# A three-part language-model tower on one core: the place of the output projection and of one ScalarE decay inside a pass

**Trace summary.** The page is one execution under the profiler, slowest core; times in us unless marked ns, Lnnn a source line. Parts: engine busy times, 40 slices in busy tenths (PEclk is TensorE's granted clock), DMA queues, the critical chain, the costliest instruction groups (busy, mean ns, idle before and its releaser), DMA issues.

```text
span 1508.7 us, 14090 instructions
## 1 busy us (share of the span) xinstructions
PE 1208.2 (80%) x4136; PEld 554.7 (37%) x4136; DVE 1305.2 (87%) x1403; ACT 989.0 (66%) x1684; POOL 1153.4 (76%) x604
## 2 busy tenths in 40 slices
PE   4776796878868877788666788699998999899876
PEld 1322333324333343243233433244444544354344
DVE  2888888889888898889899999999788878878887
ACT  4786675766866767767466667666575567546556
POOL 6879789798796987978977265599669767978813
PEclk9899999899898998999988899999999899999978
DMA  5421021121210221202210122100000000010001
GB/s 80 154 85 59 22 94 70 68 79 41 95 60 29 84 71 67 77 21 96 81 52 22 42 63 79 44 25 0 1 1 1 1 1 1 0 32 10 1 1 43
DMA packets 22845, 69.85 MB, mean 46 GB/s; under 512 B 4296, under 2 KB 8464, under 8 KB 18576
## 3 DMA queue, kind: packets, MB, share of 16 engines
q1 hardware_dynamic: 22000, 67.38, 12.8%
q0 software_dynamic: 768, 1.57, 0.9%
HBM read 67.11 MB, written 1.84 MB: 46 GB/s over the span
## 4 chain that ended last, share of the span: by engine, by line
PE 29%; DVE 24%; POOL 16%; issue 15%; ACT 9%; POOLq 3%; DVEq 3%; ACTq 1%; DMA 0%
DVE hs L1182 4%; POOL dbu L515 4%; POOL dbu L474 4%; PE ps L1676 4%; DVE decay L1182 3%; DVE arena L1187 3%; POOL arena L482 3%; PE ps L1805 3%; PE ps L1806 2%; PE ps L1807 2%; PE ps L1809 2%; PE ps L1808 2%; PE ps L1651 2%; POOL decay L474 2%; POOLq L462 2%
## 5 line engine op out<-in xcount | busy, mean ns | idle before, releaser
L680 ACT ACTIVATE ps<-delta,tok_par 128x512 f32<-128x512 f32 x384 | 257.1, 685 | 141.2 <-DVE decay L1182 92.2
L515 POOL TENSOR_TENSOR dbu<-xdt,decay 128x512 f32<-128x512 f32 x192 | 251.2, 1321 | 91.1 <-ACT decay L956 89.9
L474 POOL TENSOR_TENSOR dbu<-xdt,arena 128x1536 f32<-128x1536 f32 x85 | 300.5, 3535 | 0.2 <-issue 0.2
L1676 PE MATMUL ps<-arena,ident 128*128 128x512 f32 x512 | 269.9, 653 | 1.9 <-DVE arena L1187 1.9
L1391 DVE TENSOR_TENSOR_SCAN hs<-ps,dbu 128x512 f32<-128x512 f32 x192 | 228.0, 1209 | 9.2 <-ACT ps L948 6.7
L956 ACT ACTIVATE decay<-ps,rmax 128x512 f32<-128x512 f32 x192 | 130.8, 682 | 100.0 <-PE ps L1809 95.5
L1670 PE MATMUL ps<-arena 128*128 128x512 bf16 x128 | 53.9, 421 | 163.7 <-DVE arena L1187 163.6
L948 ACT ACTIVATE ps<-delta,mix_par 128x512 f32<-128x512 f32 x192 | 131.8, 686 | 72.0 <-DVE hs L1391 68.1
L1182 DVE TENSOR_TENSOR_SCAN hs<-ps,dbu 128x512 f32<-128x512 f32 x129 | 148.9, 1204 | 12.2 <-ACT ps L680 11.7
L1182 DVE TENSOR_TENSOR_SCAN decay<-ps,dbu 128x512 f32<-128x512 f32 x129 | 148.9, 1203 | 9.3 <-ACT ps L680 7.4
L1676 PEld LDWEIGHTS ps<-arena,ident 128*128 128x128 f32 x512 | 103.8, 207 | 123.6 <-issue 114.1
(11 more groups left out here) (306 smaller groups left out, 2792.7 us busy)
## 6 DMA issues: line engine op xcount, KB each, us to landing
arena<-b_scratch SPq DMA_DIRECT2D x32, 1024.0 KB, 4.7
wstage<-in_mix_pieces SPq DMA_DIRECT2D x35, 384.0 KB, 3.2
arena<-in_mix_pieces SPq DMA_DIRECT2D x10, 768.0 KB, 4.4
wstage<-in_mix_pieces SPq DMA_DIRECT2D x6, 768.0 KB, 4.4
out<-h SPq DMA_DIRECT2D x4, 384.0 KB, 2.6
arena<-in_L_tok_in_proj_w SPq DMA_DIRECT2D x2, 576.0 KB, 5.4
xdt<-in_mix_pieces SPq DMA_DIRECT2D x1, 768.0 KB, 6.4
arena<-in_ffn_in SPq DMA_DIRECT2D x1, 768.0 KB, 5.6
```

Source lines behind the costliest of these rows:

```text
L474: g.tensor_tensor(dbu_slot(i), xdt_t, row.to_broadcast([P, NC, T]), ALU.mult).then_inc(s("dbu_done"), 1)
L515: g.tensor_tensor(dbu[:, u % 2, c, :], xdt_m[:, c, :], b_m[:, c, :], ALU.mult).then_inc(s("m_dbu_done"), 1)
L680: A(bank(decay_bank(n, c)), delta2[:, it % 2, c, :], ACT.Exp, scale=A_tok[:, it // SEQS, c, n:n + 1]).then_inc(s("decay_ready"), 1)
L1676: last = mm(bank(c), ident[:, :], prod[:, n % 2, c, :], start=False, stop=n == NS - 1)
```

**Starting point.**

| what | value |
|---|---|
| time, median of 3 runs | 1511.19 us (1509.32 to 1512.1) |
| profiled execution, its time | 1510.49 us |
| its span in the trace | 1508.7 us |
| TensorE busy | 1208.2 us (80%) |
| VectorE busy | 1305.2 us (87%) |
| ScalarE busy | 989.0 us (66%) |
| GpSimd busy | 1153.4 us (76%) |
| mean granted TensorE clock | 0.919 |
| first `gate` (L1195) begins | 150.9 us |
| seventh `gate` begins | 744.5 us |
| eighth `gate` begins | 837.9 us |

**Computes.**

```python
for i in range(N_LAYER):                                   # 2 layers, x: (4, 512, 192)
    x = x + _mamba_block(_rmsnorm(x, norm_w[i]), ...)
# _mamba_block
xr, res = jnp.split(x @ in_proj_w, 2, axis=-1)             # 384 channels each
xr = silu(causal_conv4(xr) + conv_b)
dt, Bm, Cm = jnp.split(xr @ x_proj_w, [12, 28], axis=-1)
delta = softplus(dt @ dt_proj_w + dt_proj_b)
# 16 states: h = exp(delta*A)*h + delta*B*u along the tokens; y = sum over states of C*h
y = selective_scan(xr, delta, A, Bm, Cm, D)
return y * silu(res) @ out_proj_w
```

**Patch.** The output projection of pass p is run by TensorE in states 13 and 14 of pass p + 1, where it was run in states 0 and 1; the additions on VectorE follow after states 14 and 15. Only the projection of the seventh pass stays in states 0 and 1 (of the eighth). The waits are renumbered to match. And ScalarE issues the third decay of a state ahead of the copy of C in states 0 to 5, and behind it, as before, in the others.

```diff
+        def out_states(it):
+
+            return (13, 14) if it < ITS - 1 else (0, 1)
@@ SyncE
-                if it == SEQS:
-                    sp.wait_ge(s("out_done"), 2 * it)
+                if it == SEQS + 1:
+                    sp.wait_ge(s("out_done"), 2 * SEQS)
                     output_weights(1)
@@ ScalarE
                 for n in range(NS):
-                    copy_c(it, n)
+                    if n > 5:
+                        copy_c(it, n)
                     decays(it, n, 2)
+                    if n <= 5:
+                        copy_c(it, n)
@@ VectorE
             def finish(it, n):
                 if n == 0:
                     gate(it)
-                if n in (1, 2):
-                    add_half(it, n - 1)
+                if n - 1 in out_states(it + 1):
+                    add_half(it, n - 1 - out_states(it + 1)[0])
@@ TensorE, conv_proj
                 if c == 1 and nx >= 2:
-                    pe.wait_ge(s("h_added"), nx + 1)
+                    pe.wait_ge(s("h_added"), nx)
@@ TensorE, out_half
+                elif half == 0 and it == ITS - 2:
+                    pe.wait_ge(s("h_added"), it + 2)
                 elif half == 0:
-                    pe.wait_ge(s("z_copied"), NC * (it + 2))
+                    pe.wait_ge(s("z_copied"), NC * (it + 3))
@@ TensorE, loop over the states
-                    if n < 2 and it >= 1:
-                        out_half(it - 1, n)
+                    if it >= 1 and n in out_states(it):
+                        out_half(it - 1, n - out_states(it)[0])
```

**Estimate beforehand.** VectorE was taken to bound the Mamba passes, each growing by its waits. Costs of 12.0 us at the pass ends less 16.8 us of removed waits gave -4.8 us, so 1506.4 us, range 1498 to 1515.

**After the run.** Run time went down by 1.5%.

The changed kernel takes 1488.70 us (median of four runs, 1487.13 to 1494.48) against 1511.64 us of the kernel before, beside which it ran. The ratio is 0.9851, with a 95% interval of 0.9837 to 0.9864, so it is 1.5% or 22.9 us faster. The profiled execution has a span of 1487.2 us. The forecast was 1506 us with a range of 1498 to 1515; the direction was right and the size far too small.

What follows compares the result with a forecast made beforehand.

Steps and rivals of the forecast that it cites:

- The new order of the decay removes 1.35 us in seven passes: Start of a pass, state 2: VectorE's third scan no longer waits 1.35 us for ScalarE's decay; seven passes, 9.5 us.
- In state 5 the decay comes 0.60 us sooner, in eight passes: State 5: decay earlier by the length of the copy ahead, out of a 1.80 us wait; eight passes, 4.8 us.
- The convolution's 0.41 us go: Start of a pass: no projection in TensorE's way, so the convolution's wait goes; six passes, 2.5 us.
- The two halves at the end cost 2 us net a pass, 12 us in all: State 13 to the gate: about 2 us free on TensorE, some 4 us overflow; net cost 12 us over six passes.
- 4 us for the half: End of a pass: the first output half, 2.2 us, meets TensorE's low clock (0.56 granted) and takes an estimated 4 us.
- 0.87 us in state 15: End of a pass: TensorE's overflow delays the spread of C, behind whose copy state 15's third decay stands; no separate size.

**Why the prediction had the side right and the size wrong.**

**The main cause.** The gain comes from TensorE's queue, and from a stretch of low clock that came to lie elsewhere. A pass runs through the states 0 to 15, and VectorE's scan of a state needs the decays that ScalarE makes. In the kernel before, the two halves of the output projection (2.2 us each) stood in states 0 and 1 of TensorE, ahead of the spread of C (the matmul that brings a state's row of C to all partitions) and of the next pass's input projection, and VectorE, which bounds these passes, waited behind both: 1.35 us for a scan and 0.41 us for the convolution. At the end of a pass the same halves cost next to nothing, some 0.1 us. With the output projection moved alone the kernel took 1498.1 us against 1511.5, 13.4 us less; with the new order of decay and copy on ScalarE alone 1505.8, 5.7 us less; with both 1488.7, 22.9 us less. Both together give some 4 us more than the sum of the two (19.1), by medians; the intervals of the parts, about 2 to 4 us either way, leave the size of that excess open.

**The new order of the decay removes 1.35 us in seven passes: wrong for that part, right for both together, in six passes.** With the order alone the scan's wait went and the convolution's wait rose from 0.41 to 1.86 us. ScalarE was not what VectorE was short of; TensorE's queue was. The move alone clears both waits in its passes. And the 1.35 us were there in six passes only: in the eighth VectorE has no such wait in the kernel before.

**In state 5 the decay comes 0.60 us sooner, in eight passes: mis-sized.** The wait went from 1.80 to 1.42 us, 0.38 us, and in seven passes, since the eighth has no such wait: 2.7 us and not 4.8. I had taken the length of the copy ahead of it, 0.60 us; the decay began only 0.50 us behind the copy's start (578.76 to 579.26), and ScalarE now begins its load of a function table ahead of it 2.45 us and not 2.59 us before VectorE's scans of that state.

**The convolution's 0.41 us go: right.** In the changed kernel it has no wait.

**The two halves at the end cost 2 us net a pass, 12 us in all: the step that failed.** From the spread of C in state 13 to the gate the stretch grew from 14.38 to 15.40 us, 1.02 us. Of these VectorE's two additions are twice 0.46 us, which had left the start of the pass. The net cost is 0.1 us a pass, some 0.5 us in six, and not 12. Two things were wrong in the estimate. First, I charged the low clock twice: 4 us for the half, and behind it the sums at the length they had at the low clock. Measured, the half took 3.50 us at the low clock, and the four matmuls of the sum behind it then took 1.88 us instead of 3.62, since the clock was back at full by then. TensorE was 1.35 us later at the end of that state. Second, VectorE already stood at the end of a pass, 0.45 us for a decay and 0.38 us at the gate. These waits took up most of the new one, 0.87 us in state 15, which did come as forecast.

**What the prediction did not see.** In state 5 VectorE waits for ScalarE's copy of six matmuls. They took 5.20 us before and 4.03 us after, and the wait fell from 1.85 to 0.69 us in one of the passes, by 5.8 us in the six together. Nothing in the change touches these matmuls. They are shorter because TensorE's low stretch lies elsewhere: the granted clock was 0.59 in the 7.0 us around them before the change, and 0.71 in 5.6 us after it. With matmuls added in the idle time ahead of them they took 2.74 us at a granted clock of 1.00, which shows that their length is the clock's and not the queue's. The Trainium skill, in "TensorE: Matmul & The Clock Gate", Part 1, puts it so: "the default state is throttled, and activity releases the throttle". The traces agree: 2.74 us behind added work, 4.03 us behind 5.3 us of idle time. But the length of that idle time alone does not set theirs: before the change they took 5.20 us behind 4.0 us of it, and with eight matmuls added in state 12 alone they took 5.00 us behind 5.3 us.

**The account.** The forecast was -4.8 us. The end of the pass gives 11.5 us that I had charged and that were not due. The projection of state 5 gives 5.8 us in the six passes. State 5's decay takes 2.5 us back (2.3 us in these passes and not 4.8), and the start of a pass 1.4 us (10.6 and not 12.0). What lies outside the six passes gives 2.5 us, 1.4 of them in the last pass. That makes -20.7 us, and 0.9 us more of the six passes lie in no wait. The two spans differ by 21.5 us and the medians by 22.9.

**What stays open.** Which event decides in what pass the low stretch falls where: with the move alone two of six passes were 98 us long at a mean clock of 0.90, and the others 95.8 to 97.3. With both parts none was over 96.6. So the new order of the decay seems to steady it where the projection is moved, but it does not do so by itself: with the order alone the wait behind the six matmuls ranged from 0.63 to 1.98 us. Why the last pass became 1.4 us shorter is open too; two waits for decays in its middle went from 0.53 us to nothing and from 1.20 to 0.55 us.

**What to carry to other kernels.**

When a wait names one engine, look at what that engine stood behind, and who else stands behind the same thing: reordering ScalarE alone only handed 1.35 us from a scan to a convolution, and the pair of changes was worth more than either. Work put on TensorE right after an idle stretch was cheap here, since what followed it would have run at the low clock anyway (3.50 us of added work delayed TensorE by 1.35 us): charge the low clock once for the stretch, not to each piece. And before a cost is booked for a busy stretch, subtract the small waits that the critical engine has there already (0.83 us here). Count a wait in the trace in every pass before it is multiplied: the last pass had neither of the two that the forecast counted in it.

**What the runs showed of the hardware that was not expected.**

A low stretch of TensorE's clock can be pushed about more easily than removed. Eight added matmuls (16 instructions, 7.0 us, in 7.8 us of idle time) raised the granted clock at the end of the pass to full (1.00 in a window of 6 us that had 0.55; the output half went from 3.50 to 2.11 us), and the clock around state 5 fell in turn (0.56 where it was 0.72; VectorE's wait there went from 0.69 to 1.65 us): no net gain in the kernel's time. Five added matmuls ahead of state 5 brought its six from 4.03 to 2.74 us, and made a sum two states later take 3.36 us where it took 1.98. The kernel was over 12 us slower than without them, and of the 14.2 us that its six passes lost VectorE's waits were 6.3; another 6.5 us lay in a bf16 product of 32x512 on VectorE, which took 1.77 us in place of 0.69, with a GpSimd product beside it. In the kernel with the move alone the same instructions in the same order gave passes of 98.1 us at a mean granted clock of 0.90 and 95.8 us at 0.93, within one execution. In the short stretches the clock lay between its full level of 2.4 GHz (1.00) and half of it (1.2 GHz); the lowest value seen in a window of 6 us was 0.50.
